# Edge sums between exponentials, a bank pair for the edge term, and masking one tile ahead in the last block of a graph network

## The edit

The edge term gets a pair of banks of its own (a2) and the five transposed groups and the weighing share the three other pairs. TensorE makes the edge term of head h+2 before it weighs head h, no longer after. ScalarE alternates an edge sum of head h+2 with an exponential of head h+1, tile by tile, where it took all exponentials and then all edge sums. VectorE masks the first tile of head h+1 (for head 1 the first four) before it evacuates head h's groups, and copies out head h's output between the other tiles of head h+1 and the first tile of head h+2.

```diff
--- before.py
+++ after.py
@@ -415,8 +415,13 @@
         plan += list(zip([("t", 3, t) for t in range(NT)], [(2 * a2,), (2 * a2 + 1,), (2 * a3,), (2 * a3 + 1,), (2 * a0,)]))
         plan += [(("fg",), both(a1)), (("fcol",), (2 * a0 + 1,)), (("g", 0), both(a2)), (("g", 1), both(a3)),
                  (("wx", 0), both(a0)), (("wx", 1), both(a1)), (("wx", 2), both(a2))]
-        heads = [k for h in range(H3) for k in turned(h) + [("av", h)] + ([("g", h + 2)] if h + 2 < H3 else [])] + [("x", n) for n in range(3)]
-        plan += [(k, both((a0, a1, a3, a2)[n % 4])) for n, k in enumerate(heads)]
+        for h in range(H3):
+            weighed = turned(h) + [("av", h)]
+            plan += [(k, both((a0, a1, a3)[n % 3])) for n, k in enumerate(weighed[:NT])]
+            if h + 2 < H3:
+                plan += [(("g", h + 2), both(a2))]
+            plan += [(weighed[NT], both((a0, a1, a3)[NT % 3]))]
+        plan += [(("x", n), both((a0, a1, a2)[n])) for n in range(3)]
         B = bank_plan("layer", plan)
 
         dve_chain, pool_chain = Chain(sig("dve_chain")), Chain(sig("pool_chain"))
@@ -871,35 +876,37 @@
             B.release(("fg",), a.activation(halves(FG), B.halves(("fg",), 2 * H3), ACT.Copy))
             B.wait_evacuated(act, ("fcol",))
 
-            def edge_sums(h):
-
-                B.wait_filled(act, ("g", h))
-                if h >= 2:
-                    B.wait_filled(act, ("pt", h - 2, NT - 1))
+            def edge_sum(h, t):
+
+                if t == 0:
+                    B.wait_filled(act, ("g", h))
+                    if h >= 2:
+                        B.wait_filled(act, ("pt", h - 2, NT - 1))
+                z = a.activation(halves(P[:, h % 2, t, :]), B.halves(("g", h)), ACT.Identity, bias=fcol[:, t, h:h + 1])
+                if t < NT - 1:
+                    z.then_inc(sig("z_ready"), 1)
+                else:
+                    B.release(("g", h), z)
+
+            def exp3(h, t):
+                act.wait_ge(sig("masked3"), NT * h + t + 1)
+                a.activation(P[:, h % 2, t, :], P[:, h % 2, t, :], ACT.Exp, scale=-1.0, bias=negm[:, h % 2, t:t + 1],
+                             accum_out=psums[:, h % 2, t:t + 1]).then_inc(sig("exps_done3"), 1)
+
+            for h in range(2):
                 for t in range(NT):
-                    z = a.activation(halves(P[:, h % 2, t, :]), B.halves(("g", h)), ACT.Identity, bias=fcol[:, t, h:h + 1])
-                    if t < NT - 1:
-                        z.then_inc(sig("z_ready"), 1)
-                    else:
-                        B.release(("g", h), z)
-
-            def exps3(h):
-                for t in range(NT):
-                    act.wait_ge(sig("masked3"), NT * h + t + 1)
-                    a.activation(P[:, h % 2, t, :], P[:, h % 2, t, :], ACT.Exp, scale=-1.0, bias=negm[:, h % 2, t:t + 1],
-                                 accum_out=psums[:, h % 2, t:t + 1]).then_inc(sig("exps_done3"), 1)
-
-            edge_sums(0)
-            edge_sums(1)
-            exps3(0)
+                    edge_sum(h, t)
+            for t in range(NT):
+                exp3(0, t)
             for h in range(H3):
                 for j in (2, 3, 4):
                     B.wait_filled(act, ("pt", h, j))
                     B.release(("pt", h, j), a.activation(tiled(PT[:, h % 2, j, :]), B.blocks(("pt", h, j), NT), ACT.Copy))
-                if h + 1 < H3:
-                    exps3(h + 1)
-                if h + 2 < H3:
-                    edge_sums(h + 2)
+                for t in range(NT):
+                    if h + 2 < H3:
+                        edge_sum(h + 2, t)
+                    if h + 1 < H3:
+                        exp3(h + 1, t)
             for t in range(NT):
                 act.wait_ge(sig("centre_ready"), t + 1)
                 a.activation(shift[:, t:t + 1], centre[:, t:t + 1], ACT.Copy, scale=-1.0).then_inc(sig("shift_ready"), 1)
@@ -1445,8 +1452,8 @@
                 p0 = DH3 * (h % 2)
                 B.release(("av", h), v.tensor_copy(halves(OT3[p0:p0 + DH3, h // 2, :]), B.halves(("av", h), DH3, p0)))
 
-            def masked3(h):
-                for t in range(NT):
+            def masked3(h, tiles):
+                for t in tiles:
                     if t < NT - 1:
                         dve.wait_ge(sig("z_ready"), (NT - 1) * h + t + 1)
                     else:
@@ -1456,23 +1463,24 @@
                     v.tensor_tensor_reduce(out=z, in0=z, in1=LC[:, t, :], scale=-1.0, scalar=3.0e38, op0=ALU.add,
                                            op1=ALU.min, accum_out=negm[:, h % 2, t:t + 1]).then_inc(sig("masked3"), 1)
 
-            masked3(0)
+            masked3(0, range(NT))
             for n, pair in enumerate(PAIRS):
                 row_bias(B, ("wx", n), pair, V, ROWS[:, 0:1, :])
+                if n < 2:
+                    masked3(1, ((0, 1), (2, 3))[n])
             pads(dve, v.memset(PT[:, 0, :, NODES:W], 0.0))
             for h in range(H3):
-                dve.wait_ge(sig("exps_done3"), NT * (h + 1))
-
-                dve_chain(dve, v.reciprocal(rinv3[:, :, h], psums[:, h % 2, :]))
-                v.tensor_tensor(rinv3[:, :, h], rinv3[:, :, h], has2[:, :], ALU.mult)
-                if h >= 1:
-                    output(h - 1)
                 for j in (0, 1):
                     B.wait_filled(dve, ("pt", h, j))
                     B.release(("pt", h, j), v.tensor_copy(tiled(PT[:, h % 2, j, :]), B.blocks(("pt", h, j), NT)))
+                dve.wait_ge(sig("exps_done3"), NT * (h + 1))
+                dve_chain(dve, v.reciprocal(rinv3[:, :, h], psums[:, h % 2, :]))
+                v.tensor_tensor(rinv3[:, :, h], rinv3[:, :, h], has2[:, :], ALU.mult)
                 if h + 1 < H3:
-                    masked3(h + 1)
-            output(H3 - 1)
+                    masked3(h + 1, range(1, NT) if h else (NT - 1,))
+                output(h)
+                if h + 2 < H3:
+                    masked3(h + 2, (0,))
 
             def block3_end(t):
 
@@ -1939,12 +1947,12 @@
             for h in range(H3):
                 pe.wait_ge(sig("exps_done3"), NT * (h + 1))
                 turn_head(B, h)
+                if h + 2 < H3:
+                    g_rows(h + 2)
                 key = ("av", h)
                 B.claim(pe, key)
                 B.fill(wide(B.view(key, DH3, DH3 * (h % 2)), [(V[:, j, DH3 * h:DH3 * (h + 1)], PT[:, h % 2, j, :])
                                                               for j in range(NT)], out_of_psum(B, "pt", h)))
-                if h + 2 < H3:
-                    g_rows(h + 2)
 
             for h in range(H3 - 4, H3):
                 B.wait_evacuated(pe, ("av", h))
```

More of the change, by code:

```diff
@@ L1457, in masked3 @@
                                            op1=ALU.min, accum_out=negm[:, h % 2, t:t + 1]).then_inc(sig("masked3"), 1)
-            masked3(0)
+            masked3(0, range(NT))
             for n, pair in enumerate(PAIRS):
                 row_bias(B, ("wx", n), pair, V, ROWS[:, 0:1, :])
+                if n < 2:
+                    masked3(1, ((0, 1), (2, 3))[n])
             pads(dve, v.memset(PT[:, 0, :, NODES:W], 0.0))
             for h in range(H3):
+                for j in (0, 1):
+                    B.wait_filled(dve, ("pt", h, j))
+                    B.release(("pt", h, j), v.tensor_copy(tiled(PT[:, h % 2, j, :]), B.blocks(("pt", h, j), NT)))
                 dve.wait_ge(sig("exps_done3"), NT * (h + 1))
@@ L1467, in _ @@
                 v.tensor_tensor(rinv3[:, :, h], rinv3[:, :, h], has2[:, :], ALU.mult)
-                if h >= 1:
-                    output(h - 1)
-                for j in (0, 1):
-                    B.wait_filled(dve, ("pt", h, j))
-                    B.release(("pt", h, j), v.tensor_copy(tiled(PT[:, h % 2, j, :]), B.blocks(("pt", h, j), NT)))
                 if h + 1 < H3:
-                    masked3(h + 1)
-            output(H3 - 1)
+                    masked3(h + 1, range(1, NT) if h else (NT - 1,))
+                output(h)
+                if h + 2 < H3:
+                    masked3(h + 2, (0,))
             def block3_end(t):
```

## What the kernel has to compute

```python
for h in range(Ws.shape[0]):                       # 8 heads
    Wx = x @ Ws[h] + Wb[h]
    d = Wx.shape[-1]                               # 64
    s = Wx[v_tgt] @ a_w[h, :d] + Wx[v_src] @ a_w[h, d:] + a_b[h]
    s = jax.nn.leaky_relu(s, negative_slope=0.2)
    alpha = _segment_softmax(s, v_tgt, n)
    outs.append(jax.ops.segment_sum(alpha[:, None] * Wx[v_src], v_tgt, num_segments=n))
return jnp.stack(outs, axis=1).reshape(n, -1)
...
x = _layernorm(x + _L3_gnn_ref(x, edge_index, ...), axis=-1)
```

## The kernel as it stood

| | |
|---|---|
| time, median of 3 runs | 1347.97 us (1346.82 to 1350.48) |
| span of the profiled execution | 1344.7 us, mean granted TensorE clock 0.924 |
| PE busy | 1161.8 us, 86% of the span |
| DVE busy | 869.9 us, 65% |
| ACT busy | 462.3 us, 34% |
| first transposes of head 0, of head 7 | at 1235.02 us and 1318.16 us |

### Profiler output for the unedited kernel

One profiled execution on the slowest core, in us unless ns is written; L12 is line 12 of the kernel. 1 busy time (PEld: TensorE's weight loads), 2 busy tenths in 40 slices (PEclk: granted clock), 3 DMA queues, 4 the chain that ended last, 5 costly groups with the idle time before them and its releaser, 6 DMA issues.

```text
span 1344.7 us, 15018 instructions
## 1 busy us (share of the span) xinstructions
PE 1161.8 (86%) x5730; PEld 886.8 (66%) x5730; DVE 869.9 (65%) x1535; ACT 462.3 (34%) x683; POOL 266.3 (20%) x318
## 2 busy tenths in 40 slices
PE   5997736567888997899999999999999999879885
PEld 2654523334468975897779877798779877646553
DVE  6687745545654258567776667667766567955885
ACT  1111640000014432436235353246234442315783
POOL 1266238888500001000110001000100001110001
PEclk9988867788899998899999999999999999868898
DMA  6256993223151142020010301011011221100001
GB/s 183 67 151 175 271 255 69 52 46 71 14 163 56 33 132 103 7 100 27 32 63 1 102 25 64 32 63 64 22 42 32 102 62 33 39 0 1 1 1 38
DMA packets 47961, 93.95 MB, mean 70 GB/s; under 512 B 17258, under 2 KB 17658, under 8 KB 46476
## 3 DMA queue, kind: packets, MB, share of 16 engines
q1 hardware_dynamic: 27396, 71.77, 16.9%
q0 software_dynamic: 20480, 20.99, 6.7%
HBM read 74.65 MB, written 17.91 MB: 69 GB/s over the span
## 4 chain that ended last, share of the span: by engine, by line
PE 62%; DVE 14%; POOL 10%; ACT 5%; issue 4%; DMA 4%; SPq 0%; DVEq 0%; POOLq 0%; ACTq 0%
PE ps L1507 14%; PE ps L1560 14%; PE ps L1535 10%; POOL logit_ring L606 6%; PE ps L1540 5%; PE ps L1702 4%; PE ps L1594 4%; POOL arena L600 3%; PE ps L1673 2%; DMA logits_scratch<-arena 2%; PE ps L1523 2%; DVE arena L949 2%; ACT arena L804 1%; DVE arena L1456 1%; DVE weight_low L1194 1%
## 5 line engine op out<-in xcount | busy, mean ns | idle before, releaser
L1507 PE MATMUL ps<-arena 125*128 125x314 f32 (+5 forms) x820 | 227.7, 460 | 13.1 <-DVE neg_max L1063 8.9
L1507 PEld LDWEIGHTS ps<-arena 125*128 125x128 f32 (+5 forms) x820 | 143.7, 189 | 86.6 <-DVE neg_max L1063 14.3
L1673 PE MATMUL ps<-arena 125*125 125x512 f32 x192 | 119.4, 716 | 68.2 <-DVE arena L1092 68.2
L584 POOL TENSOR_TENSOR var_eps<-mean_var,ln_consts 125x1 f32<-125x1 f32 x65 | 14.2, 219 | 785.3 <-DVE mean_var L1210 565.1
L600 POOL DMA_INDIRECT arena<-value_scratch,src_idx x80 | 99.6, 1245 | 71.9 <-DMA logits_scratch<-arena 35.3
L606 POOL DMA_INDIRECT logit_ring<-logits_scratch,pair_idx x80 | 106.0, 1325 | 24.4 <-issue 24.4
L1594 PE MATMUL ps<-ident,arena 125*125 125x125 f32 x625 | 81.3, 284 | 16.1 <-ACT arena L880 7.7
L1594 PEld LDWEIGHTS ps<-ident,arena 125*125 125x125 f32 x625 | 76.0, 195 | 25.8 <-ACT arena L880 8.7
L1673 PEld LDWEIGHTS ps<-arena 125*125 125x125 f32 x192 | 32.7, 213 | 70.5 <-issue 70.0
L1674 PEld LDWEIGHTS ps<-arena 125*125 125x125 f32 x192 | 39.9, 208 | 54.7 <-issue 54.6
L1535 PE MATMUL ps<-input_high,weight_high 128*128 128x314 f32 x320 | 73.0, 309 | 2.7 <-DVE weight_low L1194 2.7
(11 more groups left out here) (276 smaller groups left out, 2667.3 us busy)
## 6 DMA issues: line engine op xcount, KB each, us to landing
logits_scratch<-arena SPq DMA_DIRECT2D x5, 2187.5 KB
arena<-in_m_w SPq DMA_DIRECT2D x8, 1024.0 KB, 6.4
arena<-in_w_up SPq DMA_DIRECT2D x4, 1024.0 KB, 8.4
arena<-in_w_down SPq DMA_DIRECT2D x4, 1024.0 KB, 10.1
arena<-in_wq SPq DMA_DIRECT2D x4, 1024.0 KB, 5.2
arena<-in_wk SPq DMA_DIRECT2D x4, 1024.0 KB, 5.2
arena<-in_wv SPq DMA_DIRECT2D x4, 1024.0 KB, 5.2
arena<-in_wo SPq DMA_DIRECT2D x4, 1024.0 KB, 5.3
```

The source lines that it names most:

```text
L1507: last = mm(out_view[:, place:place + HALF_W], w, r[:, lo:lo + HALF_W], start=n == 0, stop=n == len(pairs) - 1 and not open_end)
L1673: mm(ps[0:TILE, 512 * j:512 * j + 512], onehot, VG[slot][:, u, :], start=False, stop=True, skip_group_check=True)
```

## A guess before measuring

ScalarE's chain was to bound the last block's cycles: six took 74.4 us, a seventh about 10.4, together 84.8 against 83.1 before. That 1.7 us more, and perhaps 0.5 for the clock, gave 1350.0 us, range 1345.0 to 1354.0.

## Measured

Change in run time: +0.47%.

| | before | after |
|---|---|---|
| time, median of 5 runs each | 1348.50 us (1346.82 to 1352.55) | 1355.72 us (1354.97 to 1359.41) |
| ratio | | 1.0047, 95% interval 1.0027 to 1.0068 |
| span of the profiled execution | 1344.7 us | 1353.9 us (its own time 1355.72 us) |
| first transposes of head 0, of head 7 | 1235.02, 1318.16: 83.14 us | 1238.37, 1327.07: 88.70 us |

A forecast was written before the change was run, and what follows sets the result against it.

The forecast's parts named there:

- the chain that the forecast named: Last block's heads: edge sums of head h+2 ahead of head h+1's last exponential put ScalarE on the path to the transposes.
- the sum: Seven cycles of the last block's heads: six with edge sums, 74.4 us, plus a seventh of about 10.4, 84.8 us.
- The cycle's length: Each of six cycles with edge sums, from one head's transposes to the next: 12.4 us, 0.8 more than before.
- The difference at the full clock: Seven cycles of the last block: 84.8 us forecast against 83.1 us before, 1.7 us more.
- perhaps 0.5 us when the clock falls: Allowance for a falling TensorE clock in the last block's seven cycles, added to the 1.7 us.
- The rival that I had named: Last block: ScalarE's pairs overlap better, VectorE's 10.6 us sets the cycle, 1341 us; faster by over 0.3% had chance 0.17.

## Looking back

### Why the forecast was wrong

The kernel was forecast at 1350.0 us (1345 to 1354), that is 1.5 to 2 us slower, and measured 1355.72 us against 1348.50 us, 7.2 us slower (3.6 to 9.2 by the interval). The direction and the chain that the forecast named were right; one term of the sum was far too small, another was missing, and the near match of a third was luck.

- **The main cause: ScalarE's turns of edge sum and exponential.** The change puts five edge sums ahead of the last exponential of the next head, and TensorE's transposes wait for that exponential. That makes ScalarE's chain set the cycle, as forecast, and leaves TensorE idle for 2.12 us ahead of the transposes, behind which its clock fell five times of six, which was not forecast. With only ScalarE's old order put back, the kernel took 1350.75 us, a ratio of 1.0007 to before where the change had 1.0047. With VectorE's old order put back it stayed at 1355.42 us (1.0040), so VectorE's part did not cause the loss: the late start that it brings (below) and the 0.9 us that it takes off the cycles nearly cancel. With the exponential put first in each pair it took 1349.14 us (0.9993).
- **The cycle's length was overrated.** I forecast 12.4 us for six cycles; at the full TensorE clock they took 12.05 us, because an edge sum and an exponential in turns start every 1.47 us a pair, not every 1.52, and TensorE followed the last exponential by 0.15 us, not 0.3. Six such cycles and a last one of 9.98 us make 82.3 us, where the sum had 84.8.
- **The difference at the full clock came out by luck.** The sum compared its full-clock 84.8 us with the 83.1 us of before and got 1.7 us. But the 83.1 us hold 2.6 us of low clock, in two cycles (the forecast spoke of one) of 12.20 and 13.59 us among others of 11.6; at the full clock they are an estimated 80.6 us, and the kernel before with the new bank plan alone, whose clock did not fall, took 80.39. Measured, the difference is thus 82.3 - 80.6 = 1.7 us: both sides had been put too high by the same 2.5 us. Without the turns on ScalarE the freed banks and the earlier masking brought the seven cycles to an estimated 79.2 us, and the turns put 3.1 us on.
- **The step that failed: "perhaps 0.5 us when the clock falls".** The low clock cost the changed kernel 6.4 us, 3.8 more than it had cost the kernel before. ScalarE's chain leaves TensorE idle for 2.12 us ahead of the transposes of heads 1 to 6, where the last four cycles with edge sums before had next to none there and 1.7 us inside the transposes. At five of those six places the granted clock fell from 1.00 to 0.50 (2.4 to 1.2 GHz), and the 25 transposes, on which ScalarE's evacuations wait, took 4.3 to 4.6 us instead of 3.25; four cycles became 13.4 us and the last 10.92. One added matmul call of 0.55 us behind each weighing, whose product is overwritten, kept the clock at 1.00 and made every cycle with edge sums 12.05 us: seven cycles went from 88.70 to 82.28 us and the time from 1355.72 to 1350.69 us (ratios 1.0047 and 1.0005). I had looked at how long the engines' work was and at a low clock in the weighing, which has slack, and not at what the new idle stretch would do to the transposes, which have none. The Trainium skill, TensorE: Matmul & The Clock Gate, section "Why this matters for your kernels", warns that idle gaps between bursts of matmuls bring the clock down, but names longer gaps than the 2.12 us here; the trace agrees in kind alone, with a grant of 0.50 around the end of 2.12 us of idle.
- **The missing term: the start, 1.5 us.** VectorE masks two tiles of head 1 ahead of the last bias addition to the values, and TensorE waits for that addition: 2.44 us instead of 0.94 before the first transposes. With one of the tiles masked behind it the wait was 0.94 us again and the time 1354.32 us; 0.5 us of the gain came back as a stop in the first transposes.

Summed, from one profiled execution each: +1.7 us for the cycles at the full clock, +3.8 for the low clock and +1.5 for the start is +7.0, beside +7.2 measured. The rival that I had named, VectorE's 10.6 us setting the cycle at 1341 us, did not happen in the change, but it is what a better order gives. With one exponential taken ahead of ScalarE's evacuations, exponentials before edge sums, and the output copy ahead of VectorE's evacuations, cycles were 10.0 to 10.6 us and the time 1340.21 us (0.9918 of before, 0.9897 to 0.9940).

Still open: which idle or busy stretches lower the clock. An idle stretch of 2.12 us ahead of the same transposes had a low clock behind it in five cycles of the change and none in a sixth (and the same, five of six, in the kernels with the later masking at the start and with VectorE's old order), nor in the three cycles of the kernel with one added call that kept it. The first transposes of the changed kernel kept the full clock behind 2.44 us of idle. With ScalarE's old order and no idle before the transposes it fell twice in the weighing, which then took 10.1 and 8.4 us instead of 6.75; in the best version, whose TensorE idles least, it fell nowhere.

### What to carry to other kernels

When work is moved between engines of nearly equal load, write down for each engine what it must finish before the one result that the others wait for, and count what is put ahead of it: here the order of two statements in a loop was worth 6.6 us (ratio 0.9993 instead of 1.0047), more than the bank plan and the earlier masking together. Then look at the idle stretch that the new chain leaves on TensorE and at what comes just behind it; if that is on the chain, price it at the lower clock too, and ask first how much low clock the kernel before already pays: here it was 2.6 us of the 83.1 that the forecast started from. Change one engine's order at a time: the bank plan alone made this kernel 0.2% faster, and all three parts together made it 0.5% slower.

### What the runs showed of the hardware

Around the end of an idle stretch of 2.12 us TensorE's granted clock fell to half, at five of six such places in the changed kernel and in each of two variants with the same chain; in the changed kernel four times 0.8 to 1.5 us after it had resumed at the full clock, once 0.1 us before. With 0.55 us of added work behind each weighing it fell at none, although three of the six idle stretches were still 2.12 us long (the others 1.59). The same added work placed ahead of a weighing and three times as long was followed by low clocks in the weighing itself, in three cycles, where six added passes took 3.40 us instead of 1.80, so filling with work is no sure remedy. An exponential with its row sum and an edge sum in turns started every 1.47 us, although their durations add up to 1.60 (814 and 785 ns).
